# Raw scores to SBUF by ScalarE, maximum by VectorE, subtraction in place by GpSimd

### What is the reference?

```python
def _L0_attn_ref(x, Wq, Wk, Wv, memory, memory_norm, memory_weight):
    ...
    scores = jnp.einsum('bsqhd,bthd->bqhst', qh, kh) * scale
    probs = jax.nn.softmax(scores, axis=-1)
    a_dot = jnp.einsum('bqhst,bthd->bsqhd', probs, vh)
    ...
    out = a_dot * (1.0 - w) + a_mem * w
    return out.reshape(b, s, D_MODEL)
...
x = _layernorm(x + _L0_attn_ref(x, ...), axis=-1)
```

### What was edited?

ScalarE copies the raw scores of a batch from PSUM to `sm0`; VectorE takes the maximum there; GpSimd subtracts it in place. The scores of the batch that next uses the PSUM banks now wait for the copy (`raw0`), and not for the subtraction. On ScalarE the copy for batch b+2 stands between the exponential of batch b and the copy of the values of batch b-1. On GpSimd the subtractions stand between the additions to x. Two signals reuse semaphores.

```diff
 (GpSimd)
+            def less_max0(b):
+                pool.wait_ge(mx0_ready.sem, mx0_ready.base + b + 1)
+                scores = sm0[:, b % 2, :].rearrange("p (h t) -> p h t", t=S)
+                s0_ready.by(pool.tensor_tensor(out=scores, in0=scores, in1=wide(mx0[:, b % 2, :], 2, S), op=ALU.subtract))
+
             for j in range(NT):
+                if j == NT // 2:
+                    less_max0(0)
                 pool.wait_ge(mem_read.sem, j + 1)
                 xa_ready.by(...)
-            for j in range(NT):
-                pool.wait_ge(o0_read.sem, j + 1)
-                x0_ready.by(...)
+            for b in range(1, B + 4):
+                if b < B:
+                    less_max0(b)
+                if b >= 5 and b % 2 == 1:
+                    j = (b - 5) // 2
+                    pool.wait_ge(o0_read.sem, j + 1)
+                    x0_ready.by(...)
 (TensorE, scores0)
                 if b >= 2:
-                    pe.wait_ge(s0_ready.sem, b - 1)
+                    pe.wait_ge(raw0.sem, raw0.base + b - 1)
 (ScalarE)
+            def keep_scores0(b):
+                act.wait_ge(s0_ps.sem, b + 1)
+                if b >= 2:
+                    act.wait_ge(t0_ps.sem, b - 1)
+                raw0.by(act.activation(sm0[:, b % 2, :], bank(2 * (b % 2), 2), ACT.Copy))
...
+                if n == NT // 2 - 1:
+                    keep_scores0(0)
+            keep_scores0(1)
...
             for b in range(B + 1):
                 if b < B:
                     keep_probs0(b)
+                if b + 2 < B:
+                    keep_scores0(b + 2)
                 if b >= 1:
                     keep_values0(b - 1)
 (VectorE)
             def softmax0(b):
-                dve.wait_ge(s0_ps.sem, b + 1)
+                dve.wait_ge(raw0.sem, raw0.base + b + 1)
                 if b >= 2:
-                    dve.wait_ge(t0_ps.sem, b - 1)
-                scores = bank(2 * (b % 2), 2).rearrange("p (h t) -> p h t", t=S)
-                do(dve.tensor_reduce(mx0[:, b % 2, :], scores, AX.X, ALU.max))
-                do(dve.tensor_tensor(out=sm0[:, b % 2, :].rearrange("p (h t) -> p h t", t=S), in0=scores,
-                                     in1=wide(mx0[:, b % 2, :], 2, S), op=ALU.subtract), s0_ready)
+                    dve.wait_ge(s0_ready.sem, b - 1)
+                do(dve.tensor_reduce(mx0[:, b % 2, :], sm0[:, b % 2, :].rearrange("p (h t) -> p h t", t=S), AX.X,
+                                     ALU.max), mx0_ready)
```

More of the change, by code:

```diff
@@ L236, in build @@
         x0_ready = signal("x0_ready")
+        raw0 = again("raw0", gate_exp, 1)
+        mx0_ready = again("mx0_ready", elu_exp, 1)
         vx_ps, vx_sb, selm_ready = signal("vx_ps"), signal("vx_sb"), signal("selm_ready")
@@ L300, in build @@
         w12_in = {e: Signal(loaded[n].sem, 16) for e, n in ((6, "consts"), (7, "consts_late"))}
-        b2_in = again("b2_in", gate_exp, 1)
+        b2_in = again("b2_in", raw0, 1 + B)
         w1_in = [Signal(loaded[n].sem, 16) for n in ("x", "x_late")]
@@ L541, in build @@
         sh_silu = again("sh_silu", otx_sb, B)
-        mid_act = again("mid_act", elu_exp, 1)
+        mid_act = again("mid_act", mx0_ready, 1 + B)
         x_act = again("x_act", x_beta, NT)
@@ L732, in _ @@
             pool.wait_ge(loaded["x_rows"].sem, 16)
+            def less_max0(b):
+                pool.wait_ge(mx0_ready.sem, mx0_ready.base + b + 1)
+                scores = sm0[:, b % 2, :].rearrange("p (h t) -> p h t", t=S)
+                s0_ready.by(pool.tensor_tensor(out=scores, in0=scores, in1=wide(mx0[:, b % 2, :], 2, S), op=ALU.subtract))
             for j in range(NT):
+                if j == NT // 2:
+                    less_max0(0)
                 pool.wait_ge(mem_read.sem, j + 1)
                 xa_ready.by(pool.tensor_tensor(out=x[:, j, :], in0=x[:, j, :], in1=am[:, j % AM, :], op=ALU.add))
-            for j in range(NT):
-                pool.wait_ge(o0_read.sem, j + 1)
-                x0_ready.by(pool.tensor_tensor(out=x[:, j, :], in0=x[:, j, :],
-                                               in1=t0[:, j % 2, :, :].rearrange("p a b -> p (a b)"), op=ALU.add))
+            for b in range(1, B + 4):
[4 more added lines that the diff above has]
+                    pool.wait_ge(o0_read.sem, j + 1)
+                    x0_ready.by(pool.tensor_tensor(out=x[:, j, :], in0=x[:, j, :],
+                                                   in1=t0[:, j % 2, :, :].rearrange("p a b -> p (a b)"), op=ALU.add))
             pool.wait_ge(x_norm.sem, NT)
```

### What did one profiled run look like?

The page is one execution under the profiler, slowest core; times in us unless marked ns, Lnnn a source line. Parts: engine busy times, 40 slices in busy tenths (PEclk is TensorE's granted clock), DMA queues, the critical chain, the costliest instruction groups (busy, mean ns, idle before and its releaser), DMA issues.

```text
span 1009.4 us, 19505 instructions
## 1 busy us (share of the span) xinstructions
PE 943.3 (93%) x7768; PEld 608.2 (60%) x7768; DVE 526.8 (52%) x1062; ACT 372.7 (37%) x778; POOL 206.3 (20%) x254
## 2 busy tenths in 40 slices
PE   9999899999899999999888898888899999999995
PEld 4765543333359999997457687756554554554553
DVE  2689788898451110102882787868643232233235
ACT  2434536676623323233475378243330000000002
POOL 6021100000021322212144901830101121112111
PEclk9979999999999999999997799999799999999998
DMA  6000320000156555643241401130114113323001
GB/s 216 2 2 1 142 121 2 2 2 2 40 196 253 175 192 174 193 158 122 104 49 23 127 1 40 48 151 2 52 33 112 50 46 95 95 95 95 1 1 42
DMA packets 28843, 82.18 MB, mean 81 GB/s; under 512 B 10188, under 2 KB 17516, under 8 KB 22692
## 3 DMA queue, kind: packets, MB, share of 16 engines
q1 hardware_dynamic: 26548, 74.91, 22.8%
q0 software_dynamic: 2208, 6.03, 1.9%
HBM read 70.65 MB, written 8.55 MB: 78 GB/s over the span
## 4 chain that ended last, share of the span: by engine, by line
PE 62%; DVE 22%; issue 8%; ACT 3%; DMA 3%; SPq 1%; POOL 0%; DVEq 0%; ACTq 0%; POOLq 0%
PE psum L1219 8%; PE psum L1231 8%; DVE arena L2273 5%; PE psum L1662 5%; PE psum L1462 3%; PE psum L1650 3%; PE psum L924 3%; PE psum L1694 2%; PE psum L1628 2%; PE psum L1108 2%; PE psum L1666 2%; DVE arena L2190 2%; DVE arena L2189 2%; PE psum L1698 1%; PE psum L1391 1%
## 5 line engine op out<-in xcount | busy, mean ns | idle before, releaser
L2121 ACT ACTIVATE arena<-psum 128x512 f32<-128x512 f32 (+1 forms) x32 | 19.0, 595 | 216.2 <-PE psum L1666 216.2
L1922 ACT ACTIVATE arena<-psum,arena 128x128 f32<-128x128 f32 x184 | 52.6, 368 | 109.3 <-PE psum L1219 68.7
L2273 DVE TENSOR_REDUCE arena<-psum 128x2 f32<-128x512 f32 x128 | 82.4, 688 | 13.3 <-PE psum L1054 11.9
L1662 PE MATMUL psum<-arena 128*128 128x512 f32 (+1 forms) x192 | 89.2, 599 | 0.0
L848 POOL TENSOR_TENSOR arena<-arena 128x512 f32<-128x512 f32 (+1 forms) x32 | 40.6, 1270 | 229.4 <-ACT arena L2121 229.4
L1219 PE MATMUL psum<-arena 128*128 128x128 f32 x736 | 86.0, 275 | 0.3 <-ACT arena L1914 0.3
L1219 PEld LDWEIGHTS psum<-arena 128*128 128x128 f32 x736 | 84.1, 192 | 0.6 <-ACT arena L1914 0.6
L1231 PE MATMUL psum<-arena 128*128 x368 | 83.3, 380 | 0.0
L2717 DVE TENSOR_TENSOR arena<-psum,arena 128x512 f32<-128x512 f32 x32 | 22.1, 692 | 111.7 <-issue 99.8
L1899 ACT ACTIVATE arena<-psum 128x1024 f32<-128x1024 f32 x64 | 65.5, 1026 | 33.2 <-PE psum L1076 30.0
L2416 DVE COPY arena<-psum 128x256 f32<-128x256 f32 x23 | 9.8, 425 | 122.6 <-PE psum L1198 122.6
(11 more groups left out here) (365 smaller groups left out, 1778.4 us busy)
## 6 DMA issues: line engine op xcount, KB each, us to landing
arena<-in_w SPq DMA_DIRECT2D x31, 1024.0 KB, 8.9
arena<-in_experts SPq DMA_DIRECT2D x8, 1248.0 KB, 6.5
arena<-mixed SPq DMA_DIRECT2D x16, 256.0 KB
arena<-mixed SPq DMA_DIRECT2D x8, 512.0 KB, 9.0
arena<-returned SPq DMA_DIRECT2D x8, 256.0 KB, 5.0
kept<-arena SPq DMA_DIRECT2D x2, 1024.0 KB, 7.9
arena<-kept SPq DMA_DIRECT2D x2, 1024.0 KB, 6.6
arena<-arena SPq DMA_DIRECT2D x11, 128.0 KB, 4.7
```

What stands on the lines that cost most here:

```text
L1662: pe.matmul(out, e[w][:, k, :], xe6[:, half, k, :], start=(k == 0), stop=False)
L1922: last = act.activation(hidt[:, r % 2, ic * P:(ic + 1) * P], bank(n)[:, i * P:(i + 1) * P], ACT.Gelu, bias=b1_tile[:, r % 4, ic:ic + 1])
L2273: ax_max.by(dve.tensor_reduce(nmx[:, b % 2, :, h], bank(u % 2).rearrange("p (t s) -> p t s", t=2), AX.X, ALU.max, negate=True))
```

### How fast was the old version?

| what | value |
|---|---|
| time, median of three runs | 1008.82 us |
| time of the profiled execution | 1011.24 us |
| its span | 1009.4 us |
| TensorE busy in the span | 943.3 us (93%) |
| VectorE busy | 526.8 us (52%) |
| ScalarE busy | 372.7 us (37%) |
| GpSimd busy | 206.3 us (20%) |
| in the stretch 58.30 to 104.30 us: TensorE, VectorE, ScalarE, GpSimd busy | 42.88, 43.05, 20.63, 4.27 us of 46.00 |
| granted TensorE clock in that stretch | 0.97 |

### What happened to the run time?

New time over old: 1.0055, so slower.

The changed kernel takes 1013.75 us (median of 20 runs, 1008.89 to 1030.32) against 1008.0 us of the kernel before (20 runs, 1004.54 to 1013.56). The ratio is 1.0055 with a 95% interval of 1.0035 to 1.0074: 3.5 to 7.5 us slower. One run of the changed kernel, that of 1030.32 us at a granted clock of 0.92, was in a slower state and stands outside the ratio.

A forecast was written before the change was run, and what follows sets the result against it. The prediction took a four-engine round of 6.8 to 7.3 us per two batches as the new bound: seven take 47.6 to 51.1 us against 42.2, about 6 us more at the end, so 1015 us, 8 times in 10 between 1010 and 1021.

The forecast's parts named there:

- VectorE is the limit before, and its relief doesn't count: First self-attention loop: VectorE limits, 42.2 us for 14 batches; losing 1.24 us a batch breaks its hold, a longer round replaces it.
- A round through four engines takes over: Same loop: from one set of transposes through exponential, copy, maximum and GpSimd's subtraction to the set two batches on.
- what ties the copy to the transposes of two batches earlier: Copy of batch b+2 waits until transposes of b have read the buffer, and behind ScalarE's exponential of b, 1.02 us.
- The round would take 6.8 to 7.3 us: Two batches: exponential 1.02, copy 1.02, maximum 1.24, subtraction 2.08 to 2.55, transposes 1.09, handing over 0.35 us.
- GpSimd's times for half the elements: Earlier GpSimd work, 1.04 and 1.27 us, from which the whole subtraction was estimated at 2.08 to 2.55 us.
- the 0.35 us that I put for handing over: Allowance for handovers between engines in one round of two batches, 0.35 us.
- Seven rounds cost 5 to 9 us: Whole loop: seven rounds take 47.6 to 51.1 us against 42.2, hence 5 to 9 us more.
- A little comes back at the end: After the loop: VectorE has the earlier tiles finished sooner, leaving about 6 us of added time in all.

### Why was the prediction right, and which of its sizes were off?

The main cause of the outcome: the change moved the subtraction off VectorE, the limit of the loop, but put TensorE, ScalarE, VectorE and GpSimd one behind the other into a round that each buffer must make, 6.55 us for two batches (transposes 1.09, scores 1.07, copy 1.03, maximum 1.23, subtraction 1.91, handovers 0.22). The shorter load on VectorE could not be used, and the kernel became 3.5 to 7.5 us slower. The proof is the run that left all the new work in place and broke the round by a third buffer together with scores and copy ahead of the transposes and the exponential: 5.82 us for two batches, the loop (from the transposes of batch 1 to those of batch 15) 38.86 us against 45.86, and the kernel at 0.9971 of the time before (0.9943 to 0.9998).

In the kernel before, the transposes of batches 1, 3, 5, 7 and 9 started as follows (TensorE's timeline, 55 to 107 us); those of batch 15 started at 104.37 us, so that this loop took 42.42 us:

```profile
61.95 1.10 PE L978 MATMUL psum<-arena 128*128 128x128 f32 x8
...
67.30 1.09 PE L978 MATMUL psum<-arena 128*128 128x128 f32 x8
...
72.97 1.09 PE L978 MATMUL psum<-arena 128*128 128x128 f32 x8
...
78.64 1.09 PE L978 MATMUL psum<-arena 128*128 128x128 f32 x8
...
84.78 1.09 PE L978 MATMUL psum<-arena 128*128 128x128 f32 x8
```

- **VectorE is the limit before, and its relief doesn't count.** Right: after the change it is idle for 23.1 us in the loop, waiting for copies. But there was little to win. From 67.30 to 78.64 us TensorE's groups too followed each other without a gap, 5.67 us for two batches, and with the round broken TensorE took 5.82 us against the 6.57 of VectorE's late rounds. That run reached its last transposes at 102.14 us, only 2.2 us sooner than the kernel before; in both the clock had fallen ahead of the loop.
- **A round through four engines takes over.** Right in form. I named the buffer and ScalarE's order as what ties the copy to the transposes of two batches earlier, and took the scores to be there by then; in the trace they ended 0.02 us behind the exponential. So mine was one tie of several: with a third buffer alone the round stayed at 6.55 us, as the scores stand behind those transposes in TensorE's program; with scores and copy ahead alone it was 6.49 us. Only both together broke it.
- **The round would take 6.8 to 7.3 us.** Too long; it takes 6.55. The mis-sized term is the subtraction: I doubled GpSimd's times for half the elements (1.04 and 1.27 us) to 2.08 to 2.55 us, and it took 1.90. No run shows the 0.35 us that I put for handing over; it was 0.22.
- **Seven rounds cost 5 to 9 us.** Too much: 45.86 - 42.42 = 3.44 us between the transposes of batch 1 and of batch 15. By the lines above, the first four rounds before took 5.35, 5.67, 5.67 and 6.14 us; the three after that took 6.53 on average, as VectorE then had the finishing work of a tile in every round. The new 6.55 is a loss of 1.2, 0.9, 0.9 and 0.4 us in the first four and of next to nothing in the last three. What the forecast had too much is the mis-sized round, 0.25 to 0.7 us in each of seven.
- **Left out of the sum: the first batch.** From the end of the scores of batch 1 to its transposes the kernel before took 61.95 - 58.60 = 3.35 us, the changed one 59.99 - 55.59 = 4.40 us: copy, maximum and subtraction in line. That is 1.05 us more. In the kernel before TensorE ran at its lower level there, and its own groups held those transposes; VectorE's subtraction of that batch, from 59.99 us on for 1.22 us, was done 2.6 us after the scores. At an equal clock I so estimate 1.05 to 1.8 us more (4.40 less 2.6), together with the loop 4.5 to 5.2 us, which lies in the measured 3.5 to 7.5. No run tested this part by itself.
- **A little comes back at the end.** It doesn't. From the transposes of batch 15 to the first normalisation it took 112.19 - 104.37 = 7.82 us before. The changed kernel took 114.63 - 105.85 = 8.78 us, but at a granted clock of 0.83 from 104 to 114 us; with a third buffer added, and a granted clock of 1.00 as before, it took 113.41 - 105.59 = 7.82 us.

So the direction came out by the mechanism that was forecast, a round that takes the place of VectorE's limit. That 1015 us came so near the 1013.75 measured was in part luck: a round sized too long stood in for a first batch that was left out.

### What carries over to other kernels?

Work moved off the limiting engine comes free only if the chain that it then stands in is shorter than the limit that it relieves: sum one round of a buffer through all engines, and compare it with the load of each engine, separately for each part of the loop. If the round is the longer, look for everything that ties its start: the buffer, and the place of the producing operation on each engine it passes. Here the third buffer alone took nothing off the round of 6.55 us, the new order alone 0.06 us, and both together 0.73 us, where TensorE became the limit.

### What did the runs show of the hardware?

GpSimd's subtraction of a broadcast maximum, in place, 128x1024 in float32, took 1.90 us where VectorE, with the subtraction moved back to it, took 1.22 us for the same operands: 1.55 times. The Trainium skill ("GPSIMD Engine Reference", section "3.1 Elementwise — side-by-side cycle accounting") has 1.96 times for an addition of two tensors of 2048 elements in float32; the ratio of this kernel's subtraction is lower, and for it the measurement decides. Whether the broadcast operand is the reason wasn't tried.

VectorE's maximum and GpSimd's subtraction ran at the same time without slowing each other. In the timeline of the changed kernel:

```profile
58.03 3.93 POOL L738 TENSOR_TENSOR arena<-arena 128x1024 f32<-128x1024 f32 x2 [0.40 <-DVE arena L2212]
58.77 1.22 DVE L2212 TENSOR_REDUCE arena<-arena 128x16 f32<-128x1024 f32 x1 [0.81 <-ACT arena L1840]
```

The two subtractions in this row took 1.9 us each, and the maximum beside the first of them 1.22 us; all 16 subtractions of the kernel took 1.90 us, whatever ran beside them. The Trainium skill ("SBUF — State Buffer", section "SBUF: two separate sides") says that the port pair which the two engines share is locked on VectorE's side only by an operation with two SBUF inputs or in a two-port mode; a maximum has one input, and the trace agrees.
